# Low parts of the first experts' weights on GpSimd in the routing stage, and a new order of VectorE's first rests

**Trace summary.** One profiled execution on the slowest core, in us unless ns is written; L12 is line 12 of the kernel. 1 busy time (PEld: TensorE's weight loads), 2 busy tenths in 40 slices (PEclk: granted clock), 3 DMA queues, 4 the chain that ended last, 5 costly groups with the idle time before them and its releaser, 6 DMA issues. The chain is left out here.

```text
span 1117.4 us, 29953 instructions
## 1 busy us (share of the span) xinstructions
PE 1005.6 (90%) x10648; PEld 875.3 (78%) x10648; DVE 776.5 (69%) x2304; ACT 629.1 (56%) x1372; POOL 656.3 (59%) x813
## 2 busy tenths in 40 slices
PE   5899999999999998798999728999999528999998
PEld 3699999999999987687788516888888516988997
DVE  7577777777777776655566589777676586777884
ACT  2566667666666751633555477666666364444541
POOL 1487777777777781345666406777777213755443
PEclk9899999999999996899999859999999757999999
DMA  5221222222122211891000421333333348556500
GB/s 164 68 67 59 63 77 63 83 63 64 59 82 72 71 50 54 217 373 36 4 4 3 83 80 30 55 51 57 50 55 48 95 167 265 131 134 178 126 7 11
DMA packets 68638, 95.53 MB, mean 85 GB/s; under 512 B 12764, under 2 KB 48048, under 8 KB 68496
## 3 DMA queue, kind: packets, MB, share of 16 engines
q1 hardware_dynamic: 52464, 73.02, 20.4%
q0 software_dynamic: 16032, 20.62, 11.1%
HBM read 73.68 MB, written 22.18 MB: 86 GB/s over the span
## 5 line engine op out<-in xcount | busy, mean ns | idle before, releaser
L1913 POOL DMA_INDIRECT e_x<-rows,source x71 | 75.9, 1069 | 100.6 <-ACTq L1750 34.7
L647 ACT ACTIVATE xa_pr<-xa_pr,xa_nm 128x257 f32<-128x257 f32 x256 | 109.6, 500 | 14.6 <-DVE xa_nm L696 14.6
L630 ACT ACTIVATE xa_kT<-xa_kvp,xw_bk 128x258 fp32r<-128x258 f32 x128 | 61.0, 477 | 93.8 <-PE xa_kvp L460 86.5
L689 DVE TENSOR_SCALAR_CACHE_REDUCE xa_pr<-xa_sc 128x257 f32<-128x257 f32 x256 | 98.1, 421 | 3.7 <-PE xa_sc L485 3.6
L1924 POOL DMA_INDIRECT out_x<-e_y,target x32 | 53.7, 1679 | 74.4 <-DVE e_y L2701 64.7
L2538 PE MATMUL e_hb<-e_xTs,e_w1s 128*128 128x512 f32 x384 | 92.0, 400 | 1.9 <-issue 1.9
L2592 ACT ACTIVATE e_h<-e_hb,rc_F_b 128x512 f32<-128x512 f32 x64 | 44.1, 689 | 87.8 <-PE e_hb L2538 87.8
L700 DVE TENSOR_SCALAR xa_pT<-xa_ptp 128x512 f32<-128x512 f32 x128 | 88.0, 688 | 3.5 <-PE xa_ptp L495 1.9
L1918 POOL DMA_INDIRECT base<-e_y,place x39 | 68.9, 1767 | 34.8 <-DVE e_y L2196 21.1
L2554 PE MATMUL e_yb<-e_w2s,e_hTs 128*128 128x256 f32 x768 | 89.1, 277 | 0.0
L592 POOL TENSOR_TENSOR xa_ol<-xa_om,xa_tl 128x256 f32<-128x256 f32 x64 | 46.9, 733 | 71.6 <-DVE xa_rinv L719 71.6
(11 more groups left out here) (362 smaller groups left out, 2952.9 us busy)
## 6 DMA issues: line engine op xcount, KB each, us to landing
e_w<-in_F_W SPq DMA_DIRECT2D x16, 1024.0 KB, 9.7
w<-in_W SPq DMA_DIRECT2D x24, 512.0 KB, 10.6
xa_ctx<-in_ctxT SPq DMA_DIRECT2D x32, 257.0 KB, 3.1
xa_ctx<-in_ctxT SPq DMA_DIRECT2D x64, 128.5 KB, 3.2
xa_vb<-vlx SPq DMA_DIRECT2D x64, 128.0 KB
rows<-xs_oT SPq DMA_DIRECT2D x4, 516.0 KB, 9.9
xs_oT<-in_x SPq DMA_DIRECT2D x4, 512.0 KB, 5.6
base<-xs_oT SPq DMA_DIRECT2D x4, 512.0 KB, 4.3
```

What stands on the lines that cost most here:

```text
L647: act.activation(pr[:, par, g, :], pr[:, par, g, :], ACT.Exp, bias=nm[:, par, g:g + 1], scale=-1.0).then_inc(exp_ready, 1)
L689: dve.tensor_scalar(pr[:, par, g, :], sc[:, g, 0:S], CLAMP, None, ALU.min, ALU.min, accum_out=mx[:, par, g:g + 1]).then_inc(clip_ready, 1)
L1913: return pool.indirect_dma_start(out=out, out_offset=None, in_=rows, in_offset=bass.IndirectOffsetOnAxis(ap=index, axis=0))
```

**Timings so far.**

| | us |
|---|---|
| median of 3 runs | 1121.19 |
| the profiled execution: its time | 1119.15 |
| the profiled execution: its span | 1117.4 |
| TensorE matmul busy | 1005.6 (90%) |
| VectorE busy | 776.5 (69%) |
| GpSimd busy | 656.3 (59%) |
| ScalarE busy | 629.1 (56%) |
| low parts of W1 (8 subtractions on VectorE, L2164), 667.5 to 700.0 us | 1.216 each |
| low parts of W3 (8 subtractions on VectorE, L1948), 668.6 to 707.7 us | 1.219 each |

**Reference program.**

```python
def moe(x, Wg, W1, W2, W3):
    flat = x.reshape(-1, d)
    probs = jax.nn.softmax(flat @ Wg, axis=-1)
    topp, topi = jax.lax.top_k(probs, TOPK)
    topp = topp / (jnp.sum(topp, -1, keepdims=True) + 1e-08)
    cw = jnp.zeros((T, E), flat.dtype).at[jnp.arange(T)[:, None], topi].add(topp)
    out = jnp.zeros_like(flat)
    for e in range(E):
        h = jax.nn.silu(flat @ W1[e]) * (flat @ W3[e])
        out = out + cw[:, e:e + 1] * (h @ W2[e])
    return out.reshape(b, l, d)
```

**Patch.** GpSimd makes three low parts (W1 and W3 of expert 0, W1 of expert 1) in the routing stage, before it waits for `source`, with semaphores of their own. VectorE no longer makes these three. What is left ahead of its loop is W3 of expert 1, W1 of expert 2 and W3 of expert 2, the last of which came in step 0 of the loop before. TensorE waits for the new semaphores at tiles 0 and 1.

```diff
         @block.gpsimd
         def _(pool):
+            if not capped:
+                early_lows(pool)
             pool.wait_ge(source_ready, 1)
             gather(pool)
...
+def rest_w1_of(eng, b, e, ready="w1l_ready"):
+    eng.wait_ge(b["w1h_ready"], e + 1)
+    eng.tensor_tensor(b["w13l"][:, 4 * e:4 * e + 2, :], b["w13"][:, 4 * e:4 * e + 2, :], b["w1h"][:, 2 * e:2 * e + 2, :],
+                      ALU.subtract).then_inc(b[ready], 1)
+
+
+def rest_w3_of(eng, b, e, ready="w3l_ready"):
+    eng.wait_ge(b["w3h_ready"], e + 1)
+    eng.tensor_tensor(b["w13l"][:, 4 * e + 2:4 * e + 4, :], b["w13"][:, 4 * e + 2:4 * e + 4, :], b["w3h"][:, 2 * e:2 * e + 2, :],
+                      ALU.subtract).then_inc(b[ready], 1)
...
-REST3 = {0: (2, 3), 1: (4,), 2: (5,), 3: (6,), 5: (7,)}
+REST3 = {0: (3,), 1: (4,), 2: (5,), 3: (6,), 5: (7,)}
...
                     if static(j) and j < E:
-                        pe.wait_ge(w1l_ready, j + 1)
+                        if j < 2:
+                            pe.wait_ge(b["w1l_early"], j + 1)
+                        else:
+                            pe.wait_ge(w1l_ready, j - 1)
                     hidden(ab, par, w1h, w13l, (e * 2, e * 4)).then_inc(a_ready, 1)
...
                     if static(j) and j < E:
-                        pe.wait_ge(w3l_ready, j + 1)
+                        if j == 0:
+                            pe.wait_ge(b["w3l_early"], 1)
+                        else:
+                            pe.wait_ge(w3l_ready, j)
                     hidden(bb, par, w3h, w13l, (e * 2, e * 4 + 2)).then_inc(b_ready, 1)
...
-            rest_w1(0)
-            rest_w3_of(dve, b, 0)
+            rest_w3_of(dve, b, 1)
+            rest_w1_of(dve, b, 2)
             rest_x(0, 0)
-            rest_w1(1)
+            rest_w3_of(dve, b, 2)
             finish_shares()
-            rest_w3_of(dve, b, 1)
-            rest_w1(2)
             tiles(dve, step, 1)
...
+            def first_low_parts(pool):
+
+                rest_w1_of(pool, e1, 0, "w1l_early")
+                rest_w3_of(pool, e1, 0, "w3l_early")
+                rest_w1_of(pool, e1, 1, "w1l_early")
```

More of the change, by code:

```diff
@@ L1741, in route_phase @@
 def route_phase(nc, pre, rc, top, sel, sel_ready, weight, te, source, target, place_of, lg, capped, load, opening, early_work, scalar_work, gather,
-                weight_ready=None, first=None):
+                weight_ready=None, first=None, early_lows=None):
     J, M2 = J2 if capped else J1, 2 * T
@@ L1934, in first_experts_buffers @@
             "x_loaded": [m.sem(f"e1_x_loaded{i}") for i in range(2)], "w1h_ready": m.sem("e1_w1h_ready"),
-            "w3h_ready": m.sem("e1_w3h_ready"), "w3l_ready": m.sem("e1_w3l_ready")}
+            "w3h_ready": m.sem("e1_w3h_ready"), "w1l_ready": m.sem("e1_w1l_ready"),
+            "w1l_early": m.sem("e1_w1l_early"), "w3l_early": m.sem("e1_w3l_early"), "w3l_ready": m.sem("e1_w3l_ready")}
 def high_w1_of(act, b, e):
@@ L1966, in first_experts_phase @@
         w13, w2, w1h, w3h, w13l = b["w13"], b["w2"], b["w1h"], b["w3h"], b["w13l"]
-        x, x_loaded, w1h_ready, w3l_ready = b["x"], b["x_loaded"], b["w1h_ready"], b["w3l_ready"]
+        x, x_loaded, w1l_ready, w3l_ready = b["x"], b["x_loaded"], b["w1l_ready"], b["w3l_ready"]
         w2s = p.sb("e1_w2s", [P, 2, 2, 4, D], F32R)
@@ L1993, in first_experts_phase @@
         xl_ready = p.sem("e1_xl_ready")
-        w1l_ready = p.sem("e1_w1l_ready")
         w2h_ready = p.sem("e1_w2h_ready")
@@ L2160, in finish_shares @@
                 dve.tensor_tensor(weight[:, :, 1], weight[:, :, 1], weight[:, :, 0], ALU.mult).then_inc(share_ready, 1)
[L2162 to L2165, removed]
             def rest_w2(j, par):
@@ L2189, in step @@
                     for e in REST1.get(j, ()):
-                        rest_w1(e)
+                        rest_w1_of(dve, b, e)
                 if there(j, 1):
@@ L2825, in build_program @@
             route_phase(nc, "r1_", rc, top, sel, sel_ready[0], weight1, te, source1, target1, place1, lg1, False, write_last_rows, last_rows,
-                        lambda act: [act.wait_ge(w_loaded, 16 * 3 * E), act.wait_ge(rows1_written[0], 16), high_w1_of(act, e1, 0)], first_high_parts, first_rows)
+                        lambda act: [act.wait_ge(w_loaded, 16 * 3 * E), act.wait_ge(rows1_written[0], 16), high_w1_of(act, e1, 0)], first_high_parts, first_rows,
+                        early_lows=first_low_parts)
             first_experts_phase(nc, rc, rows1, base, shares, source1, target1, place1, te, e1, weight1, lg1, ws)
```

**Forecast.** VectorE, running without a gap, was taken to bind the loop's first steps. A gain of 1.1 us less 0.1 to 0.3 for a late gather, about 0.9, gave 1121.2 to 1120.3 us, range 1117.8 to 1122.8.

**After the run.** New time over old: 1.0058, so slower.

The kernel after takes 1126.07 us (median of 8 runs, 1124.43 to 1128.22); the kernel before, in the runs beside it, 1118.87 us (8 runs). The ratio is 1.0058, with a 95% interval of 1.0044 to 1.0073: 7.2 us slower, outside the range that was forecast.

What follows compares the result with a forecast made beforehand.

Steps and rivals of the forecast that it cites:

- GpSimd has the room: Routing stage: GpSimd, idle 28.60 us, fits three subtractions, estimated at 7.8 us, ending about when the gather is due.
- The strongest other side: Routing stage: mutual slowing with VectorE, or subtractions outlasting the list; first gather 2 to 3 us late, about 1123 us; slower 0.08.
- The gain at the first W2 product: Loop's first steps: VectorE makes one low part less, so this product starts 1.1 to 1.2 us sooner.
- The shift should stay to the end of the loop: Whole loop: later steps hang on the first W2 product and keep their own two rests, so 1.1 us stays.

Runs made afterwards that it cites:

- the second traces: The kernel before and the kernel after, each run unchanged once more for another trace: 1117.75 us before, 1128.34 us after.

**Why the prediction was wrong.**

It was forecast that the change would gain 1.1 us at the first W2 product, lose some tenths because GpSimd is just in time for the gather, and end at 1120.3 us. The kernel became 7.2 us slower (1126.07 against 1118.87 us, ratio 1.0058, 1.0044 to 1.0073).

- **Main cause: GpSimd's reads of SBUF shut VectorE out of its two-input operations, on the path that makes the list of rows.** The four `at_slot` operations of VectorE, untouched by the change, went from 4.62 to 11.09 us, and the first W1 product came 6.59 us later. With GpSimd filling the same places with zeros, so that it was busy and wrote but read nothing, they took 4.62 us and the kernel 0.9990 of the time before (0.9978 to 1.0003). With one subtraction they took 6.78 us (2.16 more for one, 6.47 for three), with three copies of one input each 7.14 us (0.84 for each), and with the three subtractions kept but one input of `at_slot` read from PSUM, 4.61 us; that kernel was 1.6 us above the kernel before, in place of 7.2.
- **"GpSimd has the room" was the step that failed.** The sum charged the subtractions with 0.1 to 0.3 us, for a gather that might be a little late; they cost 6.5 us. The step was read from GpSimd's 28.60 us of idle time and from whether its work would end before the gather. The question left out was what VectorE does in that stretch: it is the path there, and its long operations have two SBUF inputs. GpSimd was indeed in time (idle for 4.28 us before the gather), but only because VectorE had become late.
- **The strongest other side was named, and sized too small.** "The subtractions and the routing work slow each other" was given 2 to 3 us and 1123 us, and a slower kernel a chance of 0.08. Three subtractions stand in VectorE's way one after the other, for 2.1 to 2.2 us each, 6.5 us. The rows did not show that sum as such, but they had the pieces: a GpSimd operation estimated at 2.6 us, times three, as a bound for an exclusive wait is 7.8 us.
- **The gain at the first W2 product came as forecast in this kernel.** VectorE makes one low part less ahead of it, and from the first W1 to the first W2 product it is 9.96 us in place of 11.10: 1.14 us, against 1.1 to 1.2 foreseen; the second traces give 10.01 and 11.09. It hangs on when TensorE's clock rises. In three other kernels with the same order of VectorE's work the granted clock reached 1.00 at 4.6 to 5.3 us after the first W1 product in place of 3.5 to 4.0, and the gain was 0.5 to 0.8 us.
- **"The shift should stay to the end of the loop" failed too.** It holds up to the ninth scaled tile, which came 54.1 us after the first W1 product in place of 54.9 and 55.3. The tenth came at 59.9 and 60.0 us in the two traces after, and at 59.8 and 60.2 us in the two before. What binds there is the gather on GpSimd: it was issued 52.7 to 53.6 us after the first W1 product with the new order and 52.6 and 53.0 us without it, and TensorE waited for its rows for 0.64 to 1.06 us in all six traces with the new order and in neither of the kernel before. The prediction had looked at VectorE alone. Further on the traces drift apart by chance as well: from the first W2 product to the last scaled tile the six took 197.5 to 198.8 us, the two of the kernel before 194.2 and 196.3. With zeros in place of the subtractions the kernel is 1.2 us under the kernel before, with an interval that holds both 1.1 us and nothing.
- **The account:** in the first traces of both kernels, 6.5 us are lost up to the first W1 product, 1.1 us won to the first W2 product, 3.3 us lost from there to the last scaled tile, and 1.5 us come back in the stages behind the loop. That makes the 7.2 us of the two spans. Of these terms only the first two repeat in the second traces; the kernel before took 2.0 us more for the rest of the loop there. The measured ratio's interval, 4.9 to 8.2 us, holds the 5.4 us of the first two terms as well as 7.2 us.

**What to carry to other kernels.**

Idle time of GpSimd is not free for work that reads SBUF where VectorE is the path and its operations have two inputs in SBUF. Before moving work there, list VectorE's operations in the window by inputs and count each GpSimd operation's whole length against those with two (2.16 us for one subtraction here, 6.47 for three). Where the stretch can't be changed, one input of VectorE in PSUM lifted the collision for the long operations (4.61 us in place of 11.09), and so did giving GpSimd only work that writes (4.62 us). One SBUF input alone is no guarantee: one small operation with a single input was still held for 1.54 us.

A gain at the start of a loop lasts only until the next resource binds. Here 1.1 us were gone at the tenth tile, where TensorE waited for the rows that GpSimd gathers.

**What was not expected of the hardware.**

- The waiting is exclusive and takes turns: with three subtractions and four `at_slot` operations in line, each side got one operation in turn, and the blocked one is recorded as running (3.37 us for 1.22, 3.63 us for 2.3). The Trainium skill (SBUF — State Buffer, "Summary: rules for kernel authors") says that the second of the two to issue fully blocks until the first finishes. The traces agree: the first `at_slot` ends at 662.5 us, which is 659.17 plus the 2.30 us of the subtraction plus about 1.1 of its own, and with one subtraction the four `at_slot` operations took 3.37, 1.21, 1.21 and 1.21 us, one stretched and three untouched.
- Writes of GpSimd cost VectorE nothing: 4.62 us with six fills beside it, the same as with GpSimd idle. The Trainium skill (SBUF — State Buffer, "Who interferes with whom") states that a GpSimd instruction that only writes does not contend with a two-input one, and this run agrees.
- A tiny operation can be held too, and with one input: with one input of `at_slot` in PSUM, the conversion of 39 numbers in one partition (`te`) waited 1.54 us for the end of a subtraction (1.71 us in place of 0.17). The Trainium skill (SBUF — State Buffer, "Who interferes with whom") says that `tensor_scalar` can run in a mode which takes the shared port pair as well. That would explain it, but no run here tried the operation in another form.
- The same piece of work met a different clock from trace to trace: counted from the first W1 product, and with TensorE busy without a gap since then, the granted clock went from 0.50 to 1.00 after 3.5 to 4.0 us in five traces and after 4.6 to 5.3 us in three. That alone moved the first W2 product by 0.3 to 0.6 us.
